# Row factors and quantisation of a feed-forward input spread over several attention tiles, and a buffer cleared later

### Which function is being tuned?

```python
x = x + L0_xattn(layernorm(x), ctx, ctx, ...)   # 8 heads over the length, 64 x 64 scores each
x = x + L0_ffn(layernorm(x), ...)               # bit-linear, below
x = x + L1_xattn(layernorm(x), ctx, ctx, ...)
x = x + L1_ffn(layernorm(x), ...)

def L0_ffn(x, w_gate, w_up, w_down, s_gate, s_up, s_down):
    beta = mean(abs(x), -1)
    xq = clip(round(x * SQRT7 / (beta + EPS)), -8, 7) * beta          # int4
    gate, up = bitlinear(xq, w_gate, s_gate), bitlinear(xq, w_up, s_up)
    inter = up * square(relu(gate))
    gamma = max(abs(inter), -1)
    hq = clip(round(inter * 127 / (gamma + EPS)), -128, 127) * gamma / 127
    return bitlinear(hq, w_down, s_down)        # ternary weights times their mean and a scale
```

### What does the change do?

The zeros of `w_two` are written in key tile 4 and its blocks copied in key tile 5. Of the nine products, four (the quantiser's factor and the gate's) stay in attention step 9 on GpSimd and five (the factors of the up and down matmuls) move to step 11. The three quantisation passes of tile 0 move to steps 10, 11 and 12, those of tile 1 to steps 13, 14 and 15, one pass a step. The first pass waits for two products where it waited for nine, and the readers of the other factors wait for all nine of the first group.

```diff
-    def products(pool):
-        done = [13 * n + 4]
...
+    def input_products(pool):
+        pool.wait_ge(f.sc_ok, 13 * n + 4)
+        link(pool, 5, pool.tensor_scalar(s4, s4, SQRT7, None, ALU.mult))
+        link(pool, 6, pool.tensor_tensor(s4, s4, rstd, ALU.mult))
+        link(pool, 7, pool.tensor_tensor(k.ffw[:, :], k.wmean[:, :], k.ffs[:, :], ALU.mult))
+        link(pool, 8, pool.tensor_scalar(sg, beta, k.ffw[:, 0:1], None, ALU.mult))
+
+    def output_products(pool):
+        link(pool, 9, pool.tensor_scalar(su, beta, k.ffw[:, 1:2], None, ALU.mult))
+        link(pool, 10, pool.tensor_scalar(f.uabs[:, :], k.ffw[:, 1:2], -1.0, k.ffw[:, 1:2], ALU.mult, ALU.max))
+        link(pool, 11, pool.tensor_scalar(su_abs, beta, f.uabs[:, :], None, ALU.mult))
+        link(pool, 12, pool.tensor_scalar(sd, su_abs, k.ffw[:, 2:3], 1.0 / 127.0, ALU.mult, ALU.mult))
+        link(pool, 13, pool.tensor_scalar(su, su, 127.0, None, ALU.mult))
...
-def quantise(dve, k, i):
+def scaled_x(dve, k, i):
     f = k.ff
-    dve.wait_ge(f.sc_ok, 13 if i < FORE_FF else 26)
+    dve.wait_ge(f.sc_ok, 6 if i < FORE_FF else 26)
...
+def quantise(dve, k, i):
+    scaled_x(dve, k, i)
+    rounded_x(dve, k, i)
+    clipped_x(dve, k, i)
...
-            dve.memset(k.w_two[:, :, :, :], 0.0).then_inc(const_ok, 1)
-            dve.wait_ge(const_ok, len(consts) + 4)
+            dve.wait_ge(const_ok, len(consts) + 3)
...
                     if c == 0 and t == 4:
+                        dve.memset(k.w_two[:, :, :, :], 0.0).then_inc(const_ok, 1)
+                    if c == 0 and t == 5:
+                        dve.wait_ge(const_ok, CONSTS + 1)
                         dve.wait_ge(w_ok, VO_OK)
...
                 if i == FORE_STEP + 3:
                     pool.wait_ge(k.b_in, 16 * (2 + k.n_late - k.n_weights))
-                    products_s(pool)
+                    input_s(pool)
+                if i == FORE_STEP + 5:
+                    output_s(pool)
...
-                if i == FORE_STEP + 5:
-                    quantise(dve, k, 0)
-                if i == FORE_STEP + 7:
-                    quantise(dve, k, 1)
+                for tile, first in ((0, FORE_STEP + 4), (1, FORE_STEP + 7)):
+                    if i == first:
+                        scaled_x(dve, k, tile)
+                    if i == first + 1:
+                        rounded_x(dve, k, tile)
+                    if i == first + 2:
+                        clipped_x(dve, k, tile)
...
                 if i == 0:
-                    products_s(pool)
+                    input_s(pool)
+                    output_s(pool)
...
+                if i == 0:
+                    dve.wait_ge(k.ff.sc_ok, 13)
...
+                if i == 0:
+                    act.wait_ge(k.ff.sc_ok, 13)
```

More of the change, by code:

```diff
@@ L171, in row_scales, with link @@
-    return sums, inverse, products
-def quantise(dve, k, i):
+    def link(pool, at, ins):
+        ins.then_inc(f.sc_ok, 1)
+        pool.wait_ge(f.sc_ok, 13 * n + at)
+    def input_products(pool):
[4 more added lines that the diff above has]
+        link(pool, 8, pool.tensor_scalar(sg, beta, k.ffw[:, 0:1], None, ALU.mult))
@@ new lines, in output_products @@
+    def output_products(pool):
[4 more added lines that the diff above has]
+        link(pool, 13, pool.tensor_scalar(su, su, 127.0, None, ALU.mult))
+    return sums, inverse, input_products, output_products
@@ L176, in quantise, with rounded_x @@
+def scaled_x(dve, k, i):
     f = k.ff
-    dve.wait_ge(f.sc_ok, 13 if i < FORE_FF else 26)
+    dve.wait_ge(f.sc_ok, 6 if i < FORE_FF else 26)
     wait(dve, f.yr_ok, i)
     dve.tensor_scalar(f.y[:, :], k.x[:, i, :], k.mv[:, i, 0:1], k.s4[:, i:i + 1], ALU.subtract, ALU.mult).then_inc(f.y_ok, 1)
+def rounded_x(dve, k, i):
+    f = k.ff
     dve.wait_ge(f.y_ok, i + 1)
@@ L182, in quantise, with clipped_x @@
     dve.tensor_scalar(f.yr[:, :], f.y[:, :], ROUND, ROUND + 7.0, ALU.add, ALU.min).then_inc(f.yr_ok, 1)
+def clipped_x(dve, k, i):
+    f = k.ff
     dve.wait_ge(f.yr_ok, i + 1)
@@ L386, in __init__ @@
         rest = s.sb("rest", [1, 2, D])
-        CONSTS = 12
+        CONSTS = 11
         K_TURNED, O_TURNED, TWO_TURNED, Q_TURNED, PRODUCT = 1, 2, 3, 4, 5
@@ L909, in __init__ @@
         begin_x, act_x, end_x = row_rstd(k, 1, slice(0, FORE_FF), lambda e: e.wait_ge(mv_ok, FORE_FF))
-        sums_s, inverse_s, products_s = row_scales(k, 0, slice(0, FORE_FF))
+        sums_s, inverse_s, input_s, output_s = row_scales(k, 0, slice(0, FORE_FF))
         loads = later_loads(nc, a, k)
@@ L1189, in __init__ @@
         begin_x, act_x, end_x = row_rstd(k, 2, slice(FORE_FF, TILES), lambda e: e.wait_ge(att.mv_ok, TILES))
-        sums_s, inverse_s, products_s = row_scales(k, 1, slice(FORE_FF, TILES))
+        sums_s, inverse_s, input_s, output_s = row_scales(k, 1, slice(FORE_FF, TILES))
         begin_f, act_f, end_f = row_rstd(k, 3, FORE, lambda e: e.wait_ge(mv_ok, TILES // 2))
```

### What does the profiler show before the change?

How to read it: one execution, slowest core, us unless ns; L and a number is a source line. 1 busy time by engine, 2 the same in 40 slices (tenths; PEclk the granted TensorE clock), 3 DMA queues, 4 the chain that set the end, 5 groups by cost and what they waited for, 6 DMA issues and landing times. The chain is left out here.

```text
span 705.3 us, 16151 instructions
## 1 busy us (share of the span) xinstructions
PE 672.7 (95%) x5858; PEld 351.9 (50%) x5858; DVE 578.7 (82%) x976; ACT 486.3 (69%) x869; POOL 372.5 (53%) x360
## 2 busy tenths in 40 slices
PE   6999999999999998889999999999999999987997
PEld 2454454545457877634444444444444444433643
DVE  7788889898955887889999888898888988857455
ACT  3787876666635776777677757888888888864440
POOL 3111218866623785451122468899888888733234
PEclk9899999999999999999999999999999999999999
DMA  8165995988614433033434220000000000026506
GB/s 212 50 187 141 307 260 113 213 163 193 147 22 126 93 94 70 12 59 59 85 58 84 50 42 1 0 2 1 0 1 1 1 1 1 1 46 106 91 0 239
DMA packets 109490, 58.80 MB, mean 83 GB/s; under 512 B 93861, under 2 KB 93861, under 8 KB 109413
## 3 DMA queue, kind: packets, MB, share of 16 engines
q1 hardware_dynamic: 108660, 57.25, 35.2%
q10 hardware_dynamic: 752, 0.52, 0.3%
HBM read 32.00 MB, written 4.19 MB: 51 GB/s over the span
## 5 line engine op out<-in xcount | busy, mean ns | idle before, releaser
L1530 POOL TENSOR_TENSOR query_qn<-query_eq,query_rq 128x1024 f32<-128x1024 f32 x64 | 122.0, 1906 | 27.0 <-DVE query_rq L1439 25.2
L715 ACT ACTIVATE keys_ek<-keys_psK,keys_mk 128x512 f32<-128x512 f32 x128 | 86.8, 684 | 37.8 <-DVE keys_mk L565 36.3
L1430 DVE TENSOR_REDUCE query_mq<-query_psQ 128x16 bf16<-128x1024 f32 x64 | 76.4, 1193 | 20.2 <-PE query_psQ L1633 20.2
L565 DVE TENSOR_REDUCE keys_mk<-keys_psK 128x2 f32<-128x1024 f32 x64 | 77.8, 1217 | 7.9 <-PE keys_psK L771 7.5
L1436 DVE TENSOR_REDUCE query_lq<-query_eq 128x16 f32<-128x1024 f32 x64 | 77.3, 1207 | 1.7 <-ACT query_eq L1550 1.5
L1550 ACT ACTIVATE query_eq<-query_psQ 128x1024 f32<-128x1024 f32 x64 | 65.8, 1027 | 15.0 <-PE query_psQ L1647 14.1
L782 PE MATMUL keys_psT<-all_ident,keys_ek 128*128 128x128 f32 x512 | 71.5, 284 | 0.0
L1658 PE MATMUL query_psX<-all_ident,query_qn 128*128 128x128 f32 x512 | 69.9, 279 | 0.9 <-POOL query_qn L1530 0.8
L782 PEld LDWEIGHTS keys_psT<-all_ident,keys_ek 128*128 128x128 f32 x512 | 56.1, 143 | 28.6 <-issue 20.4
L794 PE MATMUL keys_psG<-keys_eT,keys_cT 128*64 128x512 f32 x256 | 69.0, 617 | 0.9 <-issue 0.9
L1658 PEld LDWEIGHTS query_psX<-all_ident,query_qn 128*128 128x128 f32 x512 | 54.8, 141 | 25.5 <-issue 23.1
(11 more groups left out here) (279 smaller groups left out, 1399.5 us busy)
## 6 DMA issues: line engine op xcount, KB each, us to landing
all_cf<-in_ctx_dram SPq DMA_DIRECT2D x31, 256.0 KB, 3.5
all_ring<-in_L_ffn_w_down_dram SPq DMA_DIRECT2D x8, 688.0 KB, 5.1
all_ring<-in_L_ffn_w_gate_dram SPq DMA_DIRECT2D x10, 512.0 KB, 4.9
all_ring<-in_L_ffn_w_up_dram SPq DMA_DIRECT2D x10, 512.0 KB, 4.3
all_x_res<-in_x_dram SPq DMA_DIRECT2D x4, 1024.0 KB, 7.2
out_dram<-all_x_res SPq DMA_DIRECT2D x16, 256.0 KB, 2.3
att_w_nat<-in_L_ffn_W_dram SPq DMA_DIRECT2D x4, 256.0 KB, 3.7
all_ring<-in_L_ffn_w_gate_dram SPq DMA_DIRECT2D x2, 192.0 KB, 4.4
```

Source lines behind the costliest of these rows:

```text
L565: dve.tensor_reduce(mk[:, c, :], psK[c % 2][:, :, :], X, ALU.max, negate=True).then_inc(mk_ok, 1)
L715: act.activation(ek[t % 2][b][:, c, :], psK[c % 2][:, b, :], ACT.Exp, bias=mk[:, c, b:b + 1], accum_out=le[t % 2][:, b, c:c + 1]).then_inc ...
L1430: dve.tensor_reduce(mq[g % 2][:, :, 0:HEADS], psQ[g % 2][:, :, :].rearrange("p b (h d) -> p b h d", d=D), X, ALU.max, negate=True).then_in ...
L1530: pool.tensor_tensor(qn[m % 2][:, :, :], eq[m % 3][:, :, :], rq[m % 2][:, :].unsqueeze(2).broadcast_to([P, 2 * HEADS, D]), ALU.mult).then_ ...
```

### What were the times without the change?

| | us |
|---|---|
| time, median of three runs (705.32 to 706.88) | 705.6 |
| the profiled execution: its time / the span in its profile | 707.11 / 705.3 |
| busy: TensorE, VectorE, ScalarE, GpSimd | 672.7, 578.7, 486.3, 372.5 |
| first and last score matmuls of the steps looked at (tiles 9 and 15) start | 257.15, 288.79 |
| first feed-forward matmul / first matmul for its tile 1 | 292.01 / 298.80 |
| zeros of `w_two`: start, duration on VectorE | 1.87, 0.27 |
| VectorE idle ahead of its first work on weights, at 7.59 us | 3.18 |

### What was predicted before the run?

TensorE was taken to set the pace in attention steps 9 to 15. Its waits of 2.64 us less about 0.3 left over gave some 2.3 us gain, hence 703.3 us, range 702.4 to 704.9 us.

### Did it help?

About level: a run takes 0.39% less time than it did.

| | before | after |
|---|---|---|
| time, median of 8 runs each, us | 705.97 (704.61 to 708.45) | 703.23 (702.24 to 704.68) |
| ratio after/before, 95% interval | | 0.9961 (0.9945 to 0.9976) |
| span of the profiled execution, us | 705.3 | 702.4 |
| scores of tile 9 to the first feed-forward matmul, us | 34.86 | 31.92 |

The change makes the kernel faster by 0.39%, or 2.74 us between the medians, and the interval stands for 1.7 to 3.9 us. The stage of the change is 2.94 us shorter. These are the busy times of that one stage, first of the kernel before and then of the kernel after (each number is us busy, with the count of instructions; then clock, DMA share and GB/s).

A forecast was written before the change was run, and what follows sets the result against it.

The forecast's parts named there:

- The main cause: Attention steps 9 to 15: TensorE sets the pace and is late only in four waits for other engines, 2.64 us.
- The 1.23 us behind GpSimd's products: Step 10: TensorE's wait for softmax weights goes whole once five products move and the softmax product starts near 266.4 us.
- The three other waits: TensorE's waits of 0.45, 0.48 and 0.48 us, from back-to-back quantisation passes in steps 11 and 13; most of 1.41 us goes.
- The sum: Attention steps 9 to 15: 2.64 us of waits less about 0.3 left over, some 2.3 us gained.
- The zeros: Writing zeros, 0.27 us, in a stage that TensorE bounds: gains nothing, costs 0 to 0.3 us.
- Nothing later gave the gain back: After the attention stage: all that follows starts from TensorE's end of it, so nothing later holds the gain back.
- The second tile's last pass: Step 15: the second tile's quantisation ends there, about 5 us before the feed-forward matmuls need it.
- The strongest way to a slower kernel: VectorE lacks room: six steps each overrun their 0.3 us gap by 0.1 to 0.25 us; with the zeros about 706.8 us.

### Why was the prediction right, and where a size was off?

- The main cause: TensorE paces the attention steps, and in the last of them it stood still because two other engines had put work of the next stage ahead of what it waited for. GpSimd wrote nine small products before a softmax product, and VectorE made three quantisation passes before a tile's maxima. With both spread the stage from the scores of tile 9 to the first feed-forward matmul fell from 34.86 to 31.92 us, 2.94 us, and the kernel from 705.97 to 703.23 us (ratio 0.9961, 0.9945 to 0.9976). The forecast, 703.3 us by a gain of 2.3, came out; that it lies within 0.1 us is luck. It started from 705.6 us, the median of three runs, where eight gave 705.97, and the gain was about 0.4 us larger than forecast, so two misses cancelled.
- The 1.23 us behind GpSimd's products was to vanish whole, with the softmax product starting near 266.4 us. It started at 266.48 us and TensorE didn't wait. With the nine products put back in one row, and all else as changed, TensorE waited 1.39 us at that place and the kernel took 705.12 us, 1.70 more than the changed kernel beside it.
- The three other waits (0.45, 0.48 and 0.48 us, together 1.41) were put down to the passes alone and expected to leave about 0.3 us. This term was mis-sized twice. Nothing was left: the steps ran at 4.73 us each. And the passes were not the whole cause: put back together, with the products split, they brought back twice 0.48 us but not the 0.45 us, since the first pass then took 0.54 us and not the 0.89 us that it had taken beside GpSimd's normalisation of a tile. So about 0.34 us of that wait belonged to the order on GpSimd: the split products were worth 1.66 us of the stage and the spread passes 1.35 us, each alone. The prediction read the passes of step 13 as long as those of step 11, 1.73 us; they took 1.38 us, without the normalisation beside them, and the scores after them came 0.06 us late and not 0.40.
- The sum was taken from the idle times in the trace, 2.64 us. By the starts of the groups these four waits cost 2.88 us and a fifth place without a printed wait 0.06 us, together 2.94. Ahead of the groups that read the softmax product the printed time is about 0.1 us short, because the scores' rows are drawn 0.69 us long and the next group follows 0.60 us after their start; ahead of the scores it was 0.05 us long.
- The zeros were to cost 0 to 0.3 us and gain nothing. Moved alone they gave a ratio of 1.0003 (0.9990 to 1.0016); the key tile that took them in lasted 12.02 us with and without them. A cost or a gain within that interval stays unresolved.
- Nothing later gave the gain back: the first down matmul waited 1.90 us for its transposed input before and 1.92 after, and came 2.87 us earlier; from there to the end of the profile both kernels took 394.1 to 394.2 us. The second tile's last pass ended at 291.50 us, 4.4 us ahead of the first matmul for that tile at 295.91, where about 5 us were forecast.
- The strongest way to a slower kernel, VectorE without room for six passes, didn't come about: the passes did overrun the gap ahead of the maxima, but the idle time ahead of the next residual took it up. That idle time is 0.51 us in an undisturbed step and fell to 0.21 us at the least, behind the second tile's first pass, which took 0.78 us where 0.43 to 0.54 us had been counted on. The price of this way, 706.8 us, was the old time with the overruns and the zeros on top, and took nothing off for the waits that the change removes.

### What carries over to other kernels?

Work for a later stage cost nothing here where an engine idled in each step of the present one, but only in pieces that fitted into the slack of one step: three passes in a row made TensorE wait, one a step did not. Ask what stands behind a row of small operations on their engine, and not only what they add up to; here 1.9 us of products held up one operand of the engine that sets the pace. To size a wait of TensorE, take the difference of two starts against an undisturbed step, and not the idle time printed beside the row.

### What did the runs show of the hardware that was not expected?

VectorE and GpSimd can lengthen each other's work on tiles in SBUF. Of the three passes that quantise a tile, the first, over 128x512, took 0.54 us with GpSimd idle or at its small products, and 0.89 us when it began 0.16 us into GpSimd's normalisation of a tile. A softmax product on GpSimd took 1.21 instead of 1.04 us when it began during such a pass. A product of 128x4 took 0.46 us when it began during a pass, and 0.29 us beside VectorE's sums over 128x512, so not all of VectorE's work does this. An order on GpSimd can thus lengthen VectorE's work with no dependence between them.

The Trainium skill has a rule for this (SBUF — State Buffer, "Who interferes with whom"): GpSimd shares a pair of ports with certain VectorE operations, `tensor_scalar` in a two-port mode among them, and whichever issues first holds the pair for its whole instruction while the other waits. The traces agree on who is longer: in each of the three cases it is the one that began later. They show less than a wait for the whole instruction: the pass lay beside the normalisation for 0.61 us and took 0.35 us longer, and in the changed kernel a pass that began 0.22 us before the end of a GpSimd operation took its usual 0.54 us. No run here shows in which mode the passes ran.
